# A Mamba-2 and mixture-of-experts layer on eight cores: weight transfers issued without a pause, the MLP input product in three f32r passes, and new orders of work

**Profile.** One profiled execution on the slowest core, in us unless ns is written; L12 is line 12 of the kernel. 1 busy time (PEld: TensorE's weight loads), 2 busy tenths in 40 slices (PEclk: granted clock), 3 DMA queues, 4 the chain that ended last, 5 costly groups with the idle time before them and its releaser, 6 DMA issues.

```text
span 94.8 us, 1455 instructions; the slowest of 8 cores (89.2 to 94.8 us)
## 1 busy us (share of the span) xinstructions
PE 85.2 (90%) x487; PEld 66.0 (70%) x487; DVE 53.4 (56%) x125; ACT 44.9 (47%) x108; POOL 32.9 (35%) x33
## 2 busy tenths in 40 slices
PE   3989999699999977089999999999999999999980
PEld 1347888498997953055987898867789974458970
DVE  2442469990898199946748679999140440060021
ACT  2303463779959998005084099982050034320600
POOL 0050000005135553700999627899900220000600
PEclk9999999999999999975999999999999999999999
DMA  1979999896059999999999998999920000000001
GB/s 33 212 158 266 292 344 221 233 367 270 12 149 235 239 221 273 349 314 360 304 362 320 305 378 296 309 325 311 384 114 0 0 0 0 0 0 7 0 0 55
DMA packets 4262, 19.00 MB, mean 200 GB/s; under 512 B 480, under 2 KB 1440, under 8 KB 3232
## 3 DMA queue, kind: packets, MB, share of 16 engines
q1 hardware_dynamic: 3872, 18.64, 65.2%
q10 hardware_dynamic: 384, 0.28, 0.9%
HBM read 18.75 MB, written 0.16 MB: 200 GB/s over the span
## 4 chain that ended last, share of the span: by engine, by line
PE 66%; DMA 24%; DVE 3%; SPq 2%; issue 1%; POOL 1%; ACT 0%; ACTq 0%; DVEq 0%
DMA wgu_sb<-in_wgu 15%; PE bank L912 12%; PE bank L875 8%; PE bank L972 8%; PE bank L1012 7%; DMA decay_rows<-warm 6%; PE bank L995 6%; PE bank L950 4%; PE bank L940 4%; PE bank L1028 3%; DMA x_sb<-in_x 3%; PE bank L924 2%; PE bank L901 2%; PE bank L985 2%; PE bank L960 2%; SPq L262 1%
## 5 line engine op out<-in xcount | busy, mean ns | idle before, releaser
L912 PE MATMUL bank<-wgu_sb,xr 128*128 128x352 f32 x40 | 14.2, 508 | 4.0 <-DMA wgu_sb<-in_wgu 3.3
L294 DVE SCALAR_TENSOR_TENSOR acc<-bank,pack_b,acc 128x255 f32<-128x255 f32 (+2 forms) x36 | 15.0, 472 | 4.2 <-ACT last_tap L593 2.8
L782 POOL TENSOR_TENSOR acc<-acc,last_tap 128x506 f32<-128x506 f32 x6 | 7.6, 1261 | 27.9 <-DVE acc L294 27.9
L875 PE MATMUL bank<-xrT,wx_sb 128*128 128x256 f32 x68 | 15.4, 380 | 0.0
L912 PEld LDWEIGHTS bank<-wgu_sb,xr 128*128 128x128 f32 x40 | 7.9, 205 | 8.7 <-issue 4.6
L875 PEld LDWEIGHTS bank<-xrT,wx_sb 128*128 128x128 f32 x68 | 12.6, 190 | 1.5
L787 POOL TENSOR_TENSOR m<-m,s_own 128x512 f32<-128x512 f32 x8 | 10.1, 1278 | 2.3 <-DVE m L311 2.2
L311 DVE TENSOR_TENSOR_SCAN m<-m,bank 128x512 f32<-128x512 f32 x8 | 9.5, 1203 | 2.2 <-DMA m<-decay_rows 2.2
L590 ACT ACTIVATE acc<-bank,pack_b 128x256 f32<-128x256 f32 x16 | 8.9, 568 | 2.4 <-PE bank L875 2.4
L901 PE MATMUL bank<-xrT,wz_sb 128*128 128x128 f32 x64 | 7.9, 276 | 1.0 <-DMA wz_sb<-in_wz 1.0
L901 PEld LDWEIGHTS bank<-xrT,wz_sb 128*128 128x128 f32 x64 | 7.5, 192 | 1.2 <-issue 1.2
(11 more groups left out here) (120 smaller groups left out, 127.6 us busy)
## 6 DMA issues: line engine op xcount, KB each, us to landing
wgu_sb<-in_wgu SPq DMA_DIRECT2D x5, 704.0 KB, 17.0
wz_sb<-in_wz SPq DMA_DIRECT2D x2, 1024.0 KB, 15.4
m<-decay_rows SPq DMA_DIRECT2D x2, 1024.0 KB, 11.3
wo_sb<-in_wo SPq DMA_DIRECT2D x1, 2048.0 KB, 22.6
mi_sb<-in_mi SPq DMA_DIRECT2D x2, 1024.0 KB, 34.8
wd_sb<-in_wd SPq DMA_DIRECT2D x1, 1792.0 KB, 30.8
wx_sb<-in_wx SPq DMA_DIRECT2D x3, 512.0 KB, 9.9
cp<-decay_rows SPq DMA_DIRECT2D x2, 512.0 KB, 10.9
```

Source lines behind the costliest of these rows:

```text
L294: ins = dve.scalar_tensor_tensor(a, pb[:, jj * SEQ:jj * SEQ + SEQ - s], conv_w[:, tile, TAPS - 1 - s:TAPS - s], a, ALU.mult, ALU.add)
L782: made(pool.tensor_tensor(place, place, last_tap_place(unit)[:, :, TAPS - 1:SEQ], ALU.add), "last_tap_ready")
L875: ins = pe.matmul(pb[:, jj * SEQ:jj * SEQ + SEQ], w[:, k, jj * P:jj * P + P], xrT[:, k, :], start=(k == 0), stop=(k == KH - 1))
L912: ins = pe.matmul(pb[:, 0:BLK], xnT[:, k, :], w[:, gu, k, :], start=(k == 0), stop=(k == KH - 1))
```

**Starting point.**

- time, median of 3 runs: 95.67 us (95.54 to 96.43)
- the profiled execution: its time: 96.55 us
- its span, slowest core (6): 94.8 us
- spans of the other cores: 89.2 to 92.7 us
- TensorE matmul busy: 85.2 us, 90% of the span
- weight load / VectorE / ScalarE / GpSimd busy: 66.0 / 53.4 / 44.9 / 32.9 us
- chain that ended last: PE 66%, DMA 24%, VectorE 3%, others 7%
- mean granted TensorE clock, core 6: 0.982

**Reference program.**

```python
# one core: one batch row (of 4) and one half (128 tokens) of its 256; H=256, 32 heads of 64, state 64, conv 4 taps
xn = layernorm(x)
# s: a Mamba-2 layer and an MLP on rmsnorm(xn)
xz = rmsnorm(xn, ln1_w) @ in_proj_w.T                 # z (2048), xBC (2176), dt (32)
xc = silu(depthwise_conv4(xBC) + conv_b)              # x, B, C
dt = softplus(dt_proj + dt_bias);  A = -exp(A_log)
h_t = exp(A*dt_t)*h_{t-1} + dt_t * x_t (outer) B_t;  y_t = h_t @ C_t + D*x_t
y  = rmsnorm(y * silu(z), mnorm_w) @ out_proj_w.T
x1 = xn + y
gate, up = split(rmsnorm(x1, ln2_w) @ mlp_in_w.T)     # 2 x 1024: the "MLP input product"
s  = x1 + (silu(gate) * up) @ mlp_out_w.T
# g: 8 experts of width 176, top 2 of sigmoid scores, and a shared expert of width 352
g  = silu(moe(xn))
out = x + s * g
```

**Modification.** The weights are issued back to back on SyncE's queue; the decays' broadcasts move to ScalarE's queue, behind their own wait. For mlp_in, the weights are split into a part rounded to f32r (ScalarE, high_part_mi, into space of the wgu weights) and the remainder (VectorE, low_mi, in place), x1 likewise; the product is x_high*w_high + x_high*w_low + x_low*w_high. The sum of squares of quads 0 to 2 is folded on VectorE from four tiles to one before TensorE sums it. scale_last_out moves from VectorE to ScalarE. The orders of all engines and of the banks are new.

```diff
--- before.py
+++ after.py
@@ -6,6 +6,7 @@
 
 ACT = mybir.ActivationFunctionType
 F32 = mybir.dt.float32
+F32R = mybir.dt.float32r
 BF16 = mybir.dt.bfloat16
 U32 = mybir.dt.uint32
 
@@ -57,16 +58,16 @@
 FILL_ORDER = (
...
@@ -76,16 +77,25 @@
         def sb(name, shape, dt=F32):
             return ctx.enter_context(nc.sbuf_tensor(name, shape, dt))
 
+        def sb_and_place(name, shape):
+
+            at = -(-nc.sbuf_base // 32) * 32
+            return sb(name, shape), at
+
+        def sb_over(at, name, shape, dt):
+
+            return nc.alloc_sbuf_tensor_at(name, shape, dt, offset=at)
+
         def sem(name):
             return ctx.enter_context(nc.semaphore(name))
 
 
         wx_sb = sb("wx_sb", [P, KH * XCH])
-        wgu_sb = sb("wgu_sb", [P, NBLK, GUB])
+        wgu_sb, wgu_at = sb_and_place("wgu_sb", [P, NBLK, GUB])
         wz_sb = sb("wz_sb", [P, KH, DIN])
         wd_sb = sb("wd_sb", [P, FT, HID])
         wo_sb = sb("wo_sb", [P, CT, HID])
-        mi_sb = sb("mi_sb", [P, MBLK, MIB])
+        mi_sb, mi_at = sb_and_place("mi_sb", [P, MBLK, MIB])
 
 
 
@@ -157,7 +167,11 @@
         hT = xsT[:, :, 0:P]
         gm = xr[:, OWN, :]
         x1, xg, sq1, out_sb = (x_state[:, INTER + n * HID:INTER + n * HID + HID] for n in range(4))
-        x1T = xrT[:, :, 0:P]
+
+
+        x1T = sb("x1T", [P, 2, KH, P], F32R)
+        mi_hi = [sb_over(wgu_at + 2 * b * GUB * 4, f"mi_hi{b}", [P, MIB], F32R) for b in range(MBLK)]
+        mi_lo = [sb_over(mi_at + b * MIB * 4, f"mi_lo{b}", [P, MIB], F32R) for b in range(MBLK)]
         norms = sb("norms", [P, 5])
         sum1, var1, rstd1, var_g, rstd_g = (norms[:, n:n + 1] for n in range(5))
         msg = acc[:, 0:2, :, :].rearrange("p a b t -> p a (b t)")
@@ -177,13 +191,15 @@
+        high_mi = [sem(f"high_mi{n}") for n in range(MBLK)]
+        split_mi = [sem(f"split_mi{n}") for n in range(MBLK)]
...
@@ -249,27 +265,15 @@
                     half = n - len(WX_CHUNKS) + 2
                     cols = slice(half * DIN // 2, (half + 1) * DIN // 2)
                     sp.dma_start(wz_sb[:, :, cols], wz[:, :, cols]).then_inc(loaded_wz[half], 16)
-            sp.dma_start(wgu_sb[:, 0, :], wgu[:, 0]).then_inc(loaded_gu[0], 16)
-
-            sp.wait_ge(decays_out, 2 * 16)
-            for n in range(2):
-                heads = slice(n * HEADS // 2, (n + 1) * HEADS // 2)
-                sp.dma_start(m[:, n * GROUPS // 2:(n + 1) * GROUPS // 2, :, :].rearrange("p d h t -> p (d h t)"),
-                             decay_rows[0, heads, :].rearrange("h t -> (h t)").partition_broadcast(P)).then_inc(decays_in[n], 16)
-                if n == 0:
-                    for a in range(2):
-                        heads = slice(a * HEADS // 2, (a + 1) * HEADS // 2)
-                        sp.dma_start(cp[HD * a:HD * a + HD, :, :].rearrange("p j t -> p (j t)"),
-                                     decay_rows[1, heads, :].rearrange("h t -> (h t)").partition_broadcast(HD)).then_inc(carried_in, 16)
-                    sp.dma_start(wgu_sb[:, 1, :], wgu[:, 1]).then_inc(loaded_gu[1], 16)
-            for n in range(2, NBLK):
+            for n in range(NBLK):
                 sp.dma_start(wgu_sb[:, n, :], wgu[:, n]).then_inc(loaded_gu[n], 16)
                 if n == 2:
                     sp.dma_start(wo_sb[:], wo).then_inc(loaded_wo, 16)
             sp.dma_start(wd_sb[:], wd).then_inc(loaded_wd, 16)
             for n in range(MBLK):
                 sp.dma_start(mi_sb[:, n, :], mi[:, n]).then_inc(loaded_mi[n], 16)
-            await_full(sp, ("z", QUADS - 1))
+            for q in range(QUADS):
+                await_full(sp, ("z", q))
             sp.dma_start(mo_sb, mo).then_inc(loaded_mo, 16)
             for half in range(2):
                 cols = slice(half * P, half * P + P)
@@ -305,8 +309,7 @@
             def scan(d):
 
                 dve.wait_ge(decays_in[d * 2 // GROUPS], 16)
-                if d == 0:
-                    await_full(dve, "eye")
+                await_full(dve, "eye")
                 place = m[:, d, :, :].rearrange("p h t -> p (h t)")
                 made(dve.tensor_tensor_scan(place, place, bank[FILLS["eye"][0]][:, :], 0.0, ALU.mult, ALU.add), "scanned")
 
@@ -322,7 +325,7 @@
             def expert_hidden(b):
                 pb = await_full(dve, ("up", b))
                 await_read(dve, ("g", b))
-                if b == 0:
+                if b < NE // 2:
                     reached(dve, "comb_ready")
                 for n in range(2):
                     cols = slice(n * FF, n * FF + FF)
@@ -337,8 +340,7 @@
             def scale_carried(q):
 
                 pb = await_full(dve, ("cy", q))
-                if q == 0:
-                    dve.wait_ge(carried_in, 2 * 16)
+                dve.wait_ge(carried_in, 2 * 16)
                 place = cp[:, 4 * q:4 * q + 4, :]
                 ins = dve.tensor_tensor(place, pb[:, :].rearrange("p (n t) -> p n t", t=P), place, ALU.mult)
                 is_free(ins, ("cy", q))
@@ -458,12 +460,13 @@
                 reached(dve, "route_step", 10)
                 made(dve.tensor_scalar(comb[:], wsc[:], wnorm[:, 0:1], ROUTED_SCALE, ALU.mult, ALU.mult), "comb_ready")
 
-            def scale_last_out():
-                dve.wait_ge(loaded_wo, 16)
-                dve.wait_ge(loaded_c, 16)
-                for j in range(CT - 4, CT):
-                    ins = dve.tensor_scalar(wo_sb[:, j, :], wo_sb[:, j, :], small["mnorm"][:, j:j + 1], None, ALU.mult)
-                made(ins, "last_wo_scaled")
+            def fold_squares():
+
+                reached(dve, "gsq_summed", QUADS - 2)
+                for n, width in enumerate((2 * P, P)):
+                    if n > 0:
+                        reached(dve, "gsq_folded", n)
+                    made(dve.tensor_tensor(gsq[:, 0, 0:width], gsq[:, 0, 0:width], gsq[:, 0, width:2 * width], ALU.add), "gsq_folded")
 
             def variance_g():
                 pb = await_full(dve, "ssq")
@@ -476,9 +479,23 @@
                 ins = dve.scalar_tensor_tensor(x1[:], pb[:, 0:HID], rstd_g[:, 0:1], xn[:], ALU.mult, ALU.add)
                 is_free(ins, "op")
 
+            def low_mi(b, gu):
+                dve.wait_ge(high_mi[b], gu + 1)
+                cols = slice(gu * KH * 512, (gu + 1) * KH * 512)
+                dve.tensor_tensor(mi_lo[b][:, cols], mi_sb[:, b, cols], mi_hi[b][:, cols].bitcast(F32), ALU.subtract).then_inc(split_mi[b], 1)
+
             def place_x1():
                 pb = await_full(dve, ("x1t", 1))
-                is_free(dve.tensor_scalar(x1T[:, 1, :], pb[:, 0:P], small["ln2"][:, 1:2], None, ALU.mult), ("x1t", 1))
+                dve.wait_ge(loaded_c, 16)
+                made(dve.tensor_scalar(x1T[:, 0, 1, :], pb[:, 0:P], small["ln2"][:, 1:2], None, ALU.mult), "x1T_high1")
+                for k in range(KH):
+                    if k == 0:
+                        await_full(dve, ("x1t", 0))
+                    reached(dve, f"x1T_high{k}")
+                    pb = bank[FILLS[("x1t", k)][0]]
+                    ins = dve.scalar_tensor_tensor(x1T[:, 1, k, :], pb[:, 0:P], small["ln2"][:, k:k + 1], x1T[:, 0, k, :].bitcast(F32),
+                                                   ALU.mult, ALU.subtract)
+                    is_free(ins, ("x1t", k))
 
             def variance_1():
                 reached(dve, "sum1_ready")
@@ -505,73 +522,77 @@
...
             gated(1)
+            scale_carried(3)
             gated(2)
-            scale_last_out()
+            expert_hidden(4)
+            expert_hidden(3)
             gated(3)
+            fold_squares()
             variance_g()
-            expert_hidden(4)
             residual()
-            expert_hidden(3)
+            low_mi(0, 0)
             place_x1()
             variance_1()
+            low_mi(0, 1)
+            low_mi(1, 0)
+            low_mi(1, 1)
             mlp_hidden(0)
             mlp_hidden(1)
             result(0)
@@ -681,6 +702,18 @@
                 act.dma_start(decay_rows[1].rearrange("(a j) t -> j a t", a=2), decay_t[:, 1, :]).then_inc(decays_out, 16)
                 is_free(act.activation(carry[:], pb[:, 0:HEADS], ACT.Exp), "cum")
 
+            def broadcast_decays():
+                act.wait_ge(decays_out, 2 * 16)
+                for n in range(2):
+                    heads = slice(n * HEADS // 2, (n + 1) * HEADS // 2)
+                    act.dma_start(m[:, n * GROUPS // 2:(n + 1) * GROUPS // 2, :, :].rearrange("p d h t -> p (d h t)"),
+                                  decay_rows[0, heads, :].rearrange("h t -> (h t)").partition_broadcast(P)).then_inc(decays_in[n], 16)
+                    if n == 0:
+                        for a in range(2):
+                            heads = slice(a * HEADS // 2, (a + 1) * HEADS // 2)
+                            act.dma_start(cp[HD * a:HD * a + HD, :, :].rearrange("p j t -> p (j t)"),
```

(225 more changed lines are left out.)

10 lines of the change are left out of this document (5 added, 5 removed).

**Outcome.** Slower: a run takes 5.8% more time than it did.

| | before | changed |
|---|---|---|
| time, median | 95.66 us (95.04 to 96.63, 10 runs) | 106.96 us (100.71 to 109.28, 10 runs) |
| ratio of undisturbed runs | | 1.058 (95% interval 1.047 to 1.069) |
| profiled execution: time, span | 96.55, 94.8 us | 103.72, 101.7 us |
| spans of the 8 cores | 89.2 to 94.8 us | 94.0 to 101.7 us |

The kernel became slower. In most executions of the changed kernel two to six cores also ran at a much lower clock, which is why the median stands 12% above that of before and the ratio, taken from the executions without it (100.71 and 101.81 us), only 6%.

A forecast was written before the change was run, and what follows sets the result against it. TensorE, 90% busy, was taken to bound the kernel. On core 6, 5.1 us (weights' wait and clock), 1.8 us (f32r) and 0.6 us (folding) sum to 7.5 us, less about 2 us leaves about 5.3 us: 90.4 us, range 87.8 to 94.0 us.

The forecast's parts named there:

- the removal of the wait for the second gate and up block: Experts' weights on core 6: issuing them back to back removes TensorE's 3.3 us wait and 1.8 us at lower clock, 5.1 us.
- The price of the shared bandwidth: Decays' broadcasts beside the weights: scans and heads_out may come late and open a new hole, part of about 2 us lost.
- "about 2 us": Loss set against the gains: broadcasts sharing bandwidth with the weights, and the last silu and transposes left without cover.
- the strongest way to a slower kernel: Broadcasts some 8 us late, TensorE idle, clock lost, f32r pass nearer a whole f32 record: about 98 us; slower 0.08.
- The MLP input product in 24 f32r passes: In mlp_in on every core: 24 f32r passes take 5.2 us instead of 7.00 us, 1.8 us less.
- The splitting: Splitting weights and x1 on ScalarE and VectorE, largely idle after 70 us, mostly hides under the last experts' products.
- the last silus and transposes: Ahead of mlp_in: the last silu and transposes have no long product to hide under, part of about 2 us lost.
- The folded squares: Sum of squares: folding takes away three of eight summing products, some 0.6 of 1.68 us.

**Why the prediction was wrong.**

The main cause: the decays' transfers were moved from their place in SyncE's queue, where the later weights stood behind them, to ScalarE's queue beside a weight stream without a pause. The broadcasts (3 MB) and the write before them then share the transfer engines with the weights (the 15.5 MB of SyncE's queue), and ScalarE stands at the wait for the write. On cores at full clock the broadcasts took 19 us instead of 9 to 10 us and the write 9.2 instead of 5.4 us, so the first scan began at 40.6 instead of 30.1 us, and TensorE ran out of other work. The changed kernel was 6% above the kernel before by the ratio in the table. Holding the weights until the first broadcasts had landed, with all else as changed, gave 94.3 us beside 100.2 us for the kernel before on the same chip, and putting the transfers back altogether 92.0 us. With the broadcasts issued from GpSimd's queue beside the weights, so that ScalarE stood nowhere, the kernel took 108.3 us there, and four cores whose longest wait was the one for the product of the late decays (3.9 to 5.9 us) took 101.3 to 104.5 us: the shared bandwidth is enough for a loss. Made alone in the kernel before, the transfers' change cost 11%, 111.3 us beside 100.2 us; there the hole was ScalarE's stand, with TensorE waiting 4.6 to 7.8 us for its results and hardly for the broadcasts.

- The prediction counted the removal of the wait for the second gate and up block as a gain (3.3 us, and 1.8 us of low clock behind it, on the slowest core). The wait did go. The step failed in taking the hole for one that ends with the wait: the transfers that came earlier took their bandwidth from those that the next work needed, and the changed kernel has new holes, 7.4 us more idle time on a core at full clock, and its clock falls behind them on most cores. On the slowest core that is 6.2 us beside a core with as much idle time.
- The price of the shared bandwidth. This is the step that failed most. The prediction had the mechanism, but put it in its sum at a part of "about 2 us"; in the changed kernel it and ScalarE's stand outweighed all gains together, with waits of 1.1 to 5.0 us on every core for m, the product of the broadcast decays, and the low clock behind them. It named the same thing again as the strongest way to a slower kernel: broadcasts some 8 us late, TensorE out of work, its clock lost, 98 us, with 0.08 for any slower outcome. The first three came: the first broadcast took 8.3 us longer to land. The last part of that way, an f32r pass near the cost of a whole f32 record, did not, and the kernel took 100.7 us or more all the same. The rows to size it were there: 3 MB of broadcasts, a stream that moves some 300 GB/s beside them, and 10 us for a broadcast that has the weights behind it in its own queue. An estimate from these, with half of the engines for it, is twice as long, 20 us.
- ScalarE at the head of its own queue. The prediction did not count it. ScalarE goes through its order one by one, and the wait for the decays' write and the issuing of the four transfers (2.3 us of it) held the silus behind them for 1.5 to 6.6 us; TensorE waited up to 4.7 us for their results. Before, SyncE stood there for 16.5 us, and only weight transfers stood behind it. The stand and the shared bandwidth are not independent, since the sharing made the write slower and so the stand longer. With the weights held back but ScalarE still standing (3.8 us), the kernel was 1.6 to 2.3 us slower than with SyncE as before, so in the new orders the stand without the sharing is the smaller part; in the orders of before it made the only long hole.
- The new order of TensorE. It brings a wait of 2.2 to 4.1 us on five cores for wz, the weights of the gate z: on four of them since the gate of the first quad is asked for one product earlier, on the fifth for the gate of the last quad, which now comes second of the four. The first of these waits stays when the transfers are put back (1.3 to 2.8 us), and the kernel is still 8% faster than before on that chip, so the orders, the product and the folding together are a gain. Between cores at full clock it is 1.4 us; the rest is clock that the kernel before lost there. The shares were not measured apart in time.
- The MLP input product in 24 f32r passes. Right in kind, somewhat too large: forecast 1.8 us less, by a quarter of an f32 product (0.22 us) for a pass. Measured 0.23 us a pass, 5.6 instead of 7.0 us, so 1.4 us less. The splitting stayed hidden under the experts' last products, as forecast, and the last silus and transposes, which were part of the "about 2 us", opened no hole either.
- The folded squares. Forecast 0.6 us, measured 0.7 us (1.01 instead of 1.68 us).

The two gains at the end, 2.1 us by the pieces above, stand in the trace as 1.7 us less busy time at full clock over the whole span (81.2 instead of 82.9 us), against 7.4 us more idle time. The difference is 5.7 us, the step from a core that took 89.6 us without clock loss to one that took 95.3 us.

The Trainium skill, in "DMA: Bandwidth & Descriptors", section "Queues, rings and completion order", says that each transfer engine takes turns, packet by packet, between the queues that it has work for. The traces agree: issued from ScalarE's queue or GpSimd's beside the weights the broadcasts took 20 us, from ScalarE's queue without them 10 us. By that rule a queue of one's own gives a transfer its turn, but not the engines.

**What to carry to other kernels.**

A stream of weights that pauses for a small urgent transfer may be worth its pause: before closing the pause, ask which transfer comes next on the critical path and what it costs at half the bandwidth. Put a wait for a transfer on an engine that has nothing else to do; an engine that works in order pays for it with all that stands behind, and for the issuing too. A wait for weights that come late can be shortened by asking for them later: with the old transfers the new order alone took 3.3 us of it off the slowest core and left 0.8 to 1.6 us, one block later, on four others.

**What the runs showed of the hardware.**

The granted clock has a third value beside 1.00 and 0.50. With only the transfers changed in the kernel before, TensorE of core 0 stood idle for 5.7 us from 23.6 us on, restarted at 0.50 (1.2 GHz), came back to 1.00 (2.4 GHz) at some 33 us, and at some 37 us went to 0.81, where it stayed to the end but for one dip, with one more wait of 1.2 us. Windows of that core (length, then busy us and instructions of PE, PEld, DVE, ACT, POOL, then granted clock, DMA share, GB/s):

```profile
26.00:28.00 2.00, 0.00 (x0) 0.00 (x0) 0.00 (x0) 0.00 (x0) 0.00 (x0) 0.58 1.03 304
...
30.00:32.00 2.00, 2.00 (x10) 1.82 (x9) 1.03 (x3) 2.00 (x7) 0.00 (x0) 0.50 1.00 315
32.00:34.00 2.00, 2.00 (x9) 1.69 (x8) 2.00 (x6) 0.99 (x3) 1.26 (x1) 0.72 0.99 323
34.00:36.00 2.00, 2.00 (x18) 1.97 (x18) 1.86 (x7) 1.92 (x5) 0.10 (x1) 1.00 0.98 338
36.00:38.00 2.00, 2.00 (x10) 1.47 (x10) 1.60 (x4) 1.95 (x5) 1.47 (x2) 0.90 1.04 326
38.00:40.00 2.00, 2.00 (x16) 1.86 (x16) 0.00 (x0) 2.00 (x6) 0.94 (x1) 0.81 1.00 195
...
60.00:62.00 2.00, 2.00 (x23) 1.71 (x22) 1.02 (x2) 1.80 (x5) 0.60 (x1) 0.81 1.02 303
```

The output projection's products there (minimum, median, maximum ns; first and last start):

```profile
L972 PE MATMUL bank<-wo_sb,cp x32: 435/437/694, 65.4 to 85.5; 128*128 128x256 f32 x32
```

The same products took 379 ns at full clock in the kernel before. In the profile with the transfers alone changed seven cores had a mean clock of 0.831 to 0.936, and 107.5 to 109.6 us. In other executions of the changed kernel, which have no trace, means as low came over two cores next to each other, as 0.875 and 0.875 on cores 0 and 1 with 105.7 and 105.0 us beside 96.1 to 98.5 us on the other six. Nothing like it was seen in the two kernels whose broadcasts landed early, whose cores had 0.98 to 1.00. On the same chip cores of the kernel before had means of 0.91 to 0.94 in their executions, of which there is no trace either. One of them was the slowest core each time, which is why it took 100.2 us there and not 95.7 us as in the first comparison; which level of the clock stands behind these means is not known. Whether the holes bring it, or the load of several cores at once, no run here tells.

The Trainium skill, in "TensorE: Matmul & The Clock Gate", section "Seeing it yourself", tells of a peak-current limit that takes a whole die to 13/16 of full clock (81.2%) once three cores of it do dense matmuls. The value agrees with the 0.81 here. The reach does not seem to, as far as means tell: in the execution of the changed kernel just quoted cores 0 and 1 of a die had 0.875 and cores 2 and 3 had 0.948 and 0.947. Nor does the condition always: in the profile of the kernel before all eight cores had TensorE busy for 82 us or more of their 89.2 to 94.8 us, at means of 0.98 to 1.00.
